# Second norm: variance from accumulated sums and ScalarE's squares; the later eight bias blocks on GpSimd

**Profiler page.** The page is one execution under the profiler, slowest core; times in us unless marked ns, Lnnn a source line. Parts: engine busy times, 40 slices in busy tenths (PEclk is TensorE's granted clock), DMA queues, the critical chain, the costliest instruction groups (busy, mean ns, idle before and its releaser), DMA issues.

```text
span 327.9 us, 12339 instructions
## 1 busy us (share of the span) xinstructions
PE 313.6 (96%) x4780; PEld 216.4 (66%) x4780; DVE 260.8 (80%) x661; ACT 167.9 (51%) x458; POOL 126.3 (39%) x208
## 2 busy tenths in 40 slices
PE   7789999999999999999999999999999999998994
PEld 3436656666666656566566566576567769898994
DVE  6878889666667899999999998946465558879996
ACT  2234655666666645646556456364325448643331
POOL 1068554000000455564333343425600006615896
PEclk9979999999999999999999999999999999999999
DMA  4963606254572264699391000000000000125212
GB/s 114 305 197 109 196 20 188 81 140 149 162 191 98 68 167 128 174 202 256 106 244 41 3 2 4 2 5 2 0 2 4 4 0 2 41 93 185 106 33 66
DMA packets 38697, 31.89 MB, mean 97 GB/s; under 512 B 4968, under 2 KB 36208, under 8 KB 38512
## 3 DMA queue, kind: packets, MB, share of 16 engines
q1 hardware_dynamic: 36064, 27.37, 29.8%
q0 software_dynamic: 1280, 3.15, 3.7%
q10 hardware_dynamic: 1296, 0.59, 0.7%
HBM read 23.40 MB, written 7.70 MB: 95 GB/s over the span
## 4 chain that ended last, share of the span: by engine, by line
PE 75%; DVE 9%; issue 7%; POOL 5%; ACT 2%; DMA 1%; POOLq 0%; DVEq 0%; ACTq 0%
PE ps L1311 9%; PE ps L1274 9%; PE ps L1328 9%; PE ps L1284 3%; PE ps L1227 3%; PE ps L1248 3%; PE ps L1361 3%; PE ps L1240 3%; PE ps L1399 3%; PE ps L1698 2%; PE ps L1417 2%; PE ps L1437 2%; PE ps L1218 2%; PE ps L1344 2%; POOL room L913 2%
## 5 line engine op out<-in xcount | busy, mean ns | idle before, releaser
L969 ACT ACTIVATE pT<-ps 128x512 f32<-128x512 f32 x128 | 73.6, 608 | 79.1 <-PE ps L1284 79.1
L837 POOL TENSOR_TENSOR rstd<-veps,minus_half 128x1 f32<-128x1 f32 x32 | 18.6, 583 | 107.9 <-DVE veps L452 107.8
L487 DVE TENSOR_REDUCE m_pad<-ps 128x8 f32<-128x1024 f32 x32 | 39.0, 1220 | 13.0 <-PE ps L1311 12.8
L463 DVE TENSOR_TENSOR p_sb<-qk_sb,heads 128x512 f32<-128x512 f32 x64 | 44.9, 703 | 0.9 <-ACT qk_sb L984 0.5
L490 DVE TENSOR_REDUCE m_pad<-ps 128x8 f32<-128x1024 f32 x32 | 38.8, 1213 | 0.0
L1311 PE MATMUL ps<-p_sb,qk_sb 32*128 32x512 f32 x256 | 37.2, 651 | 0.0
L1274 PE MATMUL ps<-p_sb,qk_sb 32*128 32x512 f32 x256 | 37.1, 650 | 0.0
L1328 PE MATMUL ps<-pT,p_sb 128*32 128x128 f32 x1024 | 34.6, 276 | 0.2 <-issue 0.2
L1698 PE MATMUL ps<-mexp,pT 128*128 128x128 f32 x256 | 31.9, 278 | 1.2 <-DVE pT L784 1.0
L1284 PE MATMUL ps<-mT,negsel 32*128 32x128 f32 x512 | 31.3, 358 | 0.0
L1698 PEld LDWEIGHTS ps<-mexp,pT 128*128 128x128 f32 x256 | 29.9, 192 | 2.0 <-DVE pT L784 1.8
(11 more groups left out here) (203 smaller groups left out, 676.8 us busy)
## 6 DMA issues: line engine op xcount, KB each, us to landing
room<-mask_rows SPq DMA_DIRECT2D x32, 128.0 KB, 3.9
wkv_sb<-wkv SPq DMA_DIRECT2D x23, 128.0 KB
kv_sorted<-room SPq DMA_DIRECT2D x5, 512.0 KB, 3.7
w1t_sb<-w1t SPq DMA_DIRECT2D x8, 256.0 KB, 4.2
w_sb<-w SPq DMA_DIRECT2D x8, 256.0 KB, 4.6
kv_sb<-hot_rows SPq DMA_DIRECT2D x4, 512.0 KB, 5.2
ctx_sorted<-room SPq DMA_DIRECT2D x1, 1472.0 KB, 10.2
tk<-fside SPq DMA_DIRECT2D x1, 1024.0 KB
```

The costliest lines, as they stand in the source:

```text
L463: return dve.tensor_tensor(dst, rows.unsqueeze(1).broadcast_to([128, QUADS, S]), heads[:, 0, :].unsqueeze(2).broadcast_to([128, QUADS, S]) ...
L487: dve.tensor_reduce(m4[:, 0:2, 0:QUADS], ps[:, 0:2, :].rearrange("p g (j k) -> p g j k", j=QUADS), AX.X, ALU.max).then_inc(s["max_low"], 1)
L837: pool.tensor_tensor(rstd[:, :], veps[:, :], minus_half[:, :], ALU.pow)\
L969: act.activation(pT[:, t % 2, g, :, :], quad[4 + g], ACT.Exp).then_inc(s["exped"], 1)
```

**Old kernel.**

- median of 3 runs: 330.23 us (329.94 to 330.6)
- profiled execution: 329.83 us, span 327.9 us
- TensorE busy: 313.6 us (96%)
- VectorE busy: 260.8 us (80%)
- ScalarE busy: 167.9 us (51%)
- GpSimd busy: 126.3 us (39%)
- mean granted TensorE clock: 0.994

**Task.**

```python
def _ln(x, g, b, eps=1e-05):
    mu = jnp.mean(x, -1, keepdims=True)
    v = jnp.mean((x - mu) ** 2, -1, keepdims=True)
    return (x - mu) * jax.lax.rsqrt(v + eps) * g + b

def _moe(x, wg, w1, b1, w2, b2):          # E = 8 experts, top 1, capacity 256
    gates = jax.nn.softmax(xf @ wg, axis=-1)
    idx = jnp.argmax(gates, axis=-1)
    ...
    h = jnp.einsum('ecd,edf->ecf', disp, w1) + b1[:, None, :]
    y = (jnp.einsum('ecf,efd->ecd', h, w2) + b2[:, None, :]).reshape(E * cap, D)
    return jnp.where(keep[:, None], gate_val[:, None] * y[...], 0.0).reshape(L, N, D)

y1 = _ln(x + _mha(x, in_proj_w, in_proj_b, out_proj_w, out_proj_b), ln1_g, ln1_b)
y2 = _ln(y1 + _moe(y1, wg, w1, b1, w2, b2), ln2_g, ln2_b)
return x + y2
```

**Modification.** For rows 0 to 11 the second norm no longer uses the statistics instructions. The instruction that makes z also accumulates its sum (`zsum`); ScalarE makes sum - 128 z (`less_rows`) and then the sum of its scaled squares (`row_squares`, new), and VectorE forms 128 times that plus 128 x 128 x eps for a pair (`squares_variance`, new), one row later in its order than `pair_variance` stood. Rows 12 to 15 keep the statistics. The bias blocks 8 to 15 move from ScalarE to GpSimd (`late_block`): six after `y1_row(13)`, one after each of the last two `y1_row`. The load of `w_out` signals `xw_in` and no longer a semaphore of its own.

```diff
         st16 = sb("st16", [128, B, 6])
         mv16 = sb("mv16", [128, B, 2])
         ve16 = sb("ve16", [128, B])
+        zsum = sb("zsum", [128, B])
+        zsquares = sb("zsquares", [128, B])
+        offs = sb("offs", [128, 2, D])
         half16 = sb("half16", [128, B])
         rs16 = sb("rs16", [128, B])
         spare = wkv_sb[:, :, :].rearrange("p e n -> p (e n)")
...
             sp.dma_start(ctx_sorted.rearrange("(t p) d -> p t d", p=128),
                          zeros.unsqueeze(1).broadcast_to([128, SORT_TILES, D])).then_inc(s["zero_rows"], 16)
             sp.dma_start(x_sb[:, 4:B, :], x[4:B].rearrange("b s d -> s b d")).then_inc(s["x_rest_in"], 16)
-            sp.dma_start(w_out_sb[:, 0, :], w_out).then_inc(s["attn_w_in"], 16)
+            sp.dma_start(w_out_sb[:, 0, :], w_out).then_inc(s["xw_in"], 16)
             def bucket_weights(i):
                 for t in tiles_of(i):
...
             def pair_variance(b, k):
-                dve.wait_ge(s["st_step"], B * (k + 1) + b + 1)
+                dve.wait_ge(s["st_step"], B * (k + 1) + b + 1 - (B - 4) * k)
                 for a in (b - 1, b):
                     dve.bn_aggr(mv16[:, a, :], st16[:, a, :]).then_inc(s["mv_step"], 1)
-                dve.wait_ge(s["mv_step"], B * (k + 1) + b + 1)
+                dve.wait_ge(s["mv_step"], B * (k + 1) + b + 1 - (B - 4) * k)
                 dve.tensor_scalar(ve16[:, b - 1:b + 1], mv16[:, b - 1:b + 1, 1], EPS, None, ALU.add)\
                     .then_inc(s["ve_ready"], 1)
+            def squares_variance(b):
+
+                dve.wait_ge(s["squared"], b + 1)
+                dve.tensor_scalar(ve16[:, b - 1:b + 1], zsquares[:, b - 1:b + 1], float(D), EPS * D * D, ALU.mult, ALU.add)\
+                    .then_inc(s["ve_ready"], 1)
+
             def last_variance(b):
-                dve.wait_ge(s["st_step"], 2 * B + b + 1)
+                dve.wait_ge(s["st_step"], B + b + 5)
                 dve.bn_aggr(mv16[:, b, :], st16[:, b, :]).then_inc(s["mv_step"], 1)
-                dve.wait_ge(s["mv_step"], 2 * B + b + 1)
+                dve.wait_ge(s["mv_step"], B + b + 5)
                 dve.tensor_scalar(ve16[:, b:b + 1], mv16[:, b:b + 1, 1], EPS, None, ALU.add)\
                    .then_inc(s["ve_ready"], 1)
             def z_scaled(b, k, scale):
-                dve.wait_ge(s["mv_step"], B * (k + 1) + b + 1)
+                dve.wait_ge(s["mv_step"], B * (k + 1) + b + 1 - (B - 4) * k)
                 src = bank[b % 4][:, 0:D] if k == 0 else z16[:, b, :]
                 dve.scalar_tensor_tensor(z16[:, b, :], src, mv16[:, b, 0:1], scale, ALU.subtract, ALU.mult)\
                    .then_inc(s["w_ready"], 1)
...
                         dve.wait_ge(s["gate_ready"], 2)
                     dve.wait_ge(s["ffn_done"], b + 1)
                     dve.wait_ge(s["y1_ready"], b + 1)
-                    dve.scalar_tensor_tensor(z16[:, b, :], bank[4 + b % 2][:, 0:D], gate[:, b:b + 1], y1[:, b, :],
-                                             ALU.mult, ALU.add).then_inc(s["z_ready"], 1)
-                    z_stats(b, 1)
-                    if b % 2 and b < B - 2:
+                    if b < B - 4:
+                        dve.scalar_tensor_tensor(z16[:, b, :], bank[4 + b % 2][:, 0:D], gate[:, b:b + 1], y1[:, b, :],
+                                                 ALU.mult, ALU.add, accum_out=zsum[:, b:b + 1]).then_inc(s["z_ready"], 1)
+                    else:
+                        dve.scalar_tensor_tensor(z16[:, b, :], bank[4 + b % 2][:, 0:D], gate[:, b:b + 1], y1[:, b, :],
+                                                 ALU.mult, ALU.add).then_inc(s["z_ready"], 1)
+                        z_stats(b, 1)
+                    if b % 2 == 0 and 2 <= b <= B - 4:
+                        squares_variance(b - 1)
+                    if b == B - 3:
                         pair_variance(b, 1)
                     if b == B - 2:
                         last_variance(b)
...
                 if i >= 3:
                     y1_row(2 * i - 6)
                     y1_row(2 * i - 5)
-            for b in range(B - 6, B):
+            def late_block(b):
+
+                if b == B // 2:
+                    pool.wait_ge(s["crep_copied"], 1)
+                pool.tensor_scalar(cblk[:, b, :], crep[:, :], batchof[:, b:b + 1], None, ALU.mult)\
+                    .then_inc(s["late_blocks"], 1)
+
+            for b in range(B - 6, B - 2):
                 y1_row(b)
+            for b in range(B // 2, B - 2):
+                late_block(b)
+            for b in range(B - 2, B):
+                y1_row(b)
+                late_block(b)
             def last_power(b):
                 pool.wait_ge(s["ve_ready"], B + B // 2 + b - (B // 2 - 1) + 1)
                 pool.tensor_tensor(rs16[:, b:b + 1], ve16[:, b:b + 1], half16[:, 0:1], ALU.pow).then_inc(s["rs_ready"], 1)
...
             def less_rows(b):
-                act.wait_ge(s["mv_step"], 2 * B + 2 * (b // 2) + 2)
-                act.activation(z16[:, b, :], z16[:, b, :], ACT.Identity, scale=-1.0, bias=mv16[:, b, 0:1])\
+                act.wait_ge(s["z_ready"], b + 1)
+                act.activation(z16[:, b, :], z16[:, b, :], ACT.Identity, scale=-float(D), bias=zsum[:, b:b + 1])\
                    .then_inc(s["c_ready"], 1)
+
+            def row_squares(b):
+
+                act.wait_ge(s["c_ready"], b + 1)
+                if b >= 2:
+                    act.wait_ge(s["squared"], b - 1)
+                act.activation(offs[:, b % 2, :], z16[:, b, :], ACT.Square, scale=1.0 / D, accum_out=zsquares[:, b:b + 1])\
+                   .then_inc(s["squared"], 1)
             def by_root(b):
...
                 if b == 14:
                     turned_picks_exact(0)
                     gate_exps(0)
-            for b in range(8, B):
-                bias_block(b)
             turned_picks(1)
             turned_picks_exact(1)
             gate_exps(1)
             for i in range(B // 2 - 2):
                 for b in (2 * i, 2 * i + 1):
                     less_rows(b)
+                for b in (2 * i, 2 * i + 1):
+                    row_squares(b)
                 for b in (2 * i, 2 * i + 1):
                     by_root(b)
             for b in (B - 4, B - 3):
...
             def project_out(t):
                 pe.wait_ge(s["fT_copied"], t + 1)
                 if t == 0:
-                    pe.wait_ge(s["attn_w_in"], 16)
+                    pe.wait_ge(s["xw_in"], 16)
                 if t == B:
-                    pe.wait_ge(s["xw_in"], 48)
+                    pe.wait_ge(s["xw_in"], 64)
                 pe.wait_ge(s["exped"], min(4 * t + 14, 4 * T))
                 if t >= 1:
                     pe.wait_ge(s["resid_done"], t)
...
                     pe.wait_ge(s["y1T_copied"], 13 + b)
                 else:
                     pe.wait_ge(s["z_ready"], b - 1)
-                pe.wait_ge(s["cblk_ready"], b + 1)
+                if b < B // 2:
+                    pe.wait_ge(s["cblk_ready"], b + 1)
+                else:
+                    pe.wait_ge(s["late_blocks"], b - B // 2 + 1)
                 if b == 0:
                     pe.wait_ge(s["pickT_copied"], 2)
                 if b == B // 2:
```

More of the change, by code:

```diff
@@ L200, in decoder_kernel @@
             buckets_ready scattered sorted_in sorted_more_in sorted_rest_in wkv_even wkv_odd srtT_done srtT_copied kvs_done kvs_copied kvs_even_stored
-            kvs_odd_stored kv_in_0 kv_in_1 kv_in_2 kv_in_3 kv_in_4 kv_in_5 kv_in_6 kv_in_7 times_in x_in x_more_in x_rest_in wqkv_in attn_w_in ctx_in xw_in
+            kvs_odd_stored kv_in_0 kv_in_1 kv_in_2 kv_in_3 kv_in_4 kv_in_5 kv_in_6 kv_in_7 times_in x_in x_more_in x_rest_in wqkv_in  ctx_in xw_in
             ffn_w_in experts_in ones_ready wq_ready w_ffq_ready bn_step veps_ready pow_done xn_ready xT_done xnT_copied
@@ L210, in decoder_kernel @@
             f_exped f_den_done f_ln_done f_rden_ready f_pv_done aT_ready f_proj_done z_ready w_ready y1_ready
-            y1T_done y1T_copied logits_done route_step shifted gexp_ready pick_ready gate_ready place_done
-            pickT_done pickT_copied picks_clear cblk_ready y1_rooted c_ready u_ready out_step last_rows pair_summed pair_rows hot_out hot_in_2 hot_in_3 hot_in_4 hot_in_5 hot_in_6 hot_in_7 xb_ready hot_done gated ffn_done out_rows""".split()
+            y1T_done y1T_copied logits_done route_step shifted gexp_ready pick_ready gate_ready late_blocks place_done
+            pickT_done pickT_copied picks_clear cblk_ready y1_rooted c_ready squared u_ready out_step last_rows pair_summed pair_rows hot_out hot_in_2 hot_in_3 hot_in_4 hot_in_5 hot_in_6 hot_in_7 xb_ready hot_done gated ffn_done out_rows""".split()
         assert len(names) == len(set(names))
@@ L633, in _ @@
                 if p == B - 4:
-                    dve.wait_ge(s["xw_in"], 48)
+                    dve.wait_ge(s["xw_in"], 64)
                     dve.tensor_scalar(wq_sb[:, :], wq_sb[:, :], HD ** -0.5, None, ALU.mult)\
@@ L862, in add_bo @@
```

(2 more changed lines are left out.)

**Predicted.** Three engines were nearly full in the last stage, and GpSimd's chain ended last. Its second power 4 us later, less 1.5 for thinner VectorE stream and slack and 1.3 for the faster end, left about 1.2: 331.4 us, 329.9 to 333.2.

**After the run.** The kernel now needs 0.51% more time.

The changed kernel takes 331.96 us (median of 10 runs, 331.39 to 332.61), the kernel before in the same comparison 330.4 us (329.66 to 330.83). The ratio is 1.0051, with a 95% interval of 1.0039 to 1.0063: 1.7 us slower.

A forecast was written before the change was run, and what follows sets the result against it.

The forecast's parts named there:

- slower as the likeliest case: Whole kernel: chance 0.66 of slower, 0.18 of within 0.2%, 0.16 of faster by over 0.2%.
- the trip over ScalarE: Last stage: VectorE waits after row 2 for ScalarE's squares; GpSimd's second power starts near 302.5 us instead of 298.65.
- GpSimd carries the delay to the end: GpSimd, busy 14.5 of the 16 us behind 301, keeps most of the 4 us as backlog; about 1.2 us stays.
- a thinner VectorE stream and earlier slack: Last stage: a VectorE stream without the statistics, and earlier slack, take 1.5 us off the 4 us delay.
- a fast end: GpSimd's output work behind the last wide multiply takes about half the time, 0.46 us against 843 ns; 1.3 us back.
- TensorE turns little of VectorE's relief into speed: Last stage: some 5 us leaves VectorE, but TensorE, busy 7.83 of 8 us from 309 to 317, can use little.
- moving the bias blocks gains nothing: The blocks leave ScalarE where it waited 2.32 us for the turned picks anyway, so no gain.

**Why the prediction was right in its sum, and where it was off.**

**Outcome.** Forecast was 331.4 us, in a range of 329.9 to 333.2, with slower as the likeliest case; measured were 331.96 us, ratio 1.0051 (1.0039 to 1.0063). The nearness of the sum is in part luck: the delay was 0.6 us smaller than forecast, and 1.1 us less of it came back.

**The main cause.** ScalarE can't make the squares of rows 0 and 1 before it has turned the picks of the second half. VectorE, which now needs them, stood idle for 2.28 us, until 297.40 us, and the variances of rows 2 to 11 stand one row later in its order. GpSimd's second power so started at 301.89 us instead of 298.65, 3.4 us later counted from the stage's first product, and from there GpSimd worked without a wait to the end. With VectorE's first wait for the squares moved one row later, and nothing else changed, the kernel took 330.4 us against 332.0 us for the new variance with its bias blocks on ScalarE, both against 330.1 us for the kernel before; the second power came 1.19 us earlier in the profile, and so did the end.

**That the trip over ScalarE delays VectorE and GpSimd: right.** Forecast were squares done near 297.7 us, the wide multiply near 298, the second power near 302.5; the trace has 297.37, 297.48 and 301.89. The two squares were estimated at 0.35 us each; each took 0.30 us and 0.19 us for reading the accumulator, overlapped to 0.68 us for both.

**That GpSimd carries the delay to the end: right, though not only by its own queue.** Without its multiply by g2 in rows 8 to 11, work that stands behind its last wait, the changed kernel took 330.69 us (ratio 1.0007 to the full kernel before), the kernel before 329.96 us (0.9981): the difference fell from 1.7 us to between 0.7 and 0.9 us, so about half of the loss is this work. The other half reaches the end through VectorE, whose last variance began 0.75 us later in the stage. Without GpSimd's multiply by g2 in rows 0 to 3 instead, it began where it had before the change (38.13 for 38.12 us into the stage), so this half too comes from GpSimd's late powers. With rows 0 to 3 kept on the statistics instructions TensorE's last product began 0.50 us earlier in the stage than before, and the kernel was still slower, 331.2 us.

**The size of the delay and of what comes back: off.** The forecast took 4 us and gave 2.8 back: 1.5 for a thinner VectorE stream and earlier slack, 1.3 for a fast end. Measured in the stage were 3.38 us, and 1.7 came back: 0.91 us between the second and the third power, mostly the 0.83 us that GpSimd had waited before the third power in the kernel before, and 0.80 us from there to the last power, against 1.3 for the fast end. The step that failed is the thinner stream. GpSimd's powers, multiplies and subtractions of the second norm took 26.0 us (8.7 + 8.3 + 7.9 + 1.1), before the change 25.9 us (6.7 + 10.1 + 7.9 + 1.2). GpSimd's operations are long where they meet VectorE's wide multiplies, and none of those was removed; the statistics that went had not been in its way (in the kernel before, a subtraction of GpSimd took its free 0.46 us at 311.63 us, under the statistics that ran from 311.53 to 311.82). The subtractions became 1.8 us shorter and the powers 2.0 us longer: four of the seven powers of pairs took 1.59 us or more, two before. Each of the four began 0.13 to 0.39 us behind the start of a wide multiply.

The Trainium skill, page "SBUF — State Buffer", section "Who interferes with whom", says that a VectorE instruction with two inputs in SBUF contends with a GpSimd instruction that reads SBUF, and that issue order decides who blocks. The trace agrees: a power that started 0.17 us behind a wide multiply (301.89 against 301.72 us) took 1.59 us where a free one took 0.69, and a wide multiply that started 0.02 us behind a GpSimd subtraction (318.87 against 318.85 us) took 1.51 us instead of 1.22.

**That TensorE turns little of VectorE's relief into speed: right, and it even lost.** VectorE was 5.0 us less busy over the span; the forecast's 5 us counted only what goes and left out twelve reads of the accumulator, 1.0 us in all. TensorE's stretch from 309 to 317 us was already 7.83 of 8 us busy before. Its last product began 0.56 us later in the stage, but not for the first stall: that made it wait 0.99 us at 299.08 us, and by the thirteenth of the sixteen rows only 0.13 us of the lateness was left. It came back as VectorE waited 0.62 and 0.70 us (at 314.37 and 318.79 us) for squares.

**That moving the bias blocks gains nothing: right.** With them back on ScalarE the kernel took 332.0 us, ratio 1.0052 (1.0036 to 1.0068).

**What the forecast left out.** Two things. The first is a loop. ScalarE's program makes the squares of a pair only after it has scaled the pair before by its root, and for that it waits for GpSimd's power (2.56 us at 316.90 us). So GpSimd's lateness goes on to the squares, to VectorE, and to TensorE's last products. Without GpSimd's multiply by g2 in rows 0 to 3 the two waits of VectorE were gone, and TensorE's last product began 34.78 us into the stage instead of 35.54 (34.98 before the change).

The second: the variance one row later costs without the stall too. With rows 0 to 3 on statistics the second power came on time, but GpSimd then waited 2.12 us for the first variance from squares, and the ratio was 1.0028 (1.0009 to 1.0046). This kernel had been expected back at the time before. What part the later order has in the loss once the stall is gone stays open: with the first wait moved the ratio was 1.0007 (0.9988 to 1.0026).

**What to carry to other kernels.**

Moving part of a reduction to an engine with time to spare turns one instruction stream into a round trip. Before counting the busy time saved, look at what the helping engine is waiting for in program order when the first request comes, and place the wait for its answer where it is already there: here one row later was worth 1.6 us by the medians (1.2 us in the profile). Look also at what stands ahead of the help in that engine's order later on: here each pair's squares stood behind a wait for the engine that the variance was meant to feed.

When a queue works without a pause to the end, the start of its work behind its last wait sets the end. Work removed ahead of that wait mostly turns into waiting (four operations gave 0.4 to 0.5 us, not clear of noise), work removed behind it counts (four like operations gave 1.5 us, until the next limit).

**What the runs showed of the hardware.**

- A sum accumulated beside an operation shows as an instruction of its own: 0.19 us on ScalarE behind a square of 0.30 us, 0.08 us on VectorE behind the 0.34 us that make z. The statistics instruction that they replace took 0.29 us. The Trainium skill, page "VectorE: DVE Perf Modes", section "Two Vector instructions with no wait between them", says that an operation which also writes out its accumulator is two instructions; the trace agrees for VectorE, and shows the same on ScalarE.
- GpSimd's bias blocks took 0.61 us each and were not stretched where they ran beside a wide multiply that read PSUM: six in 3.59 us from 285.23 us, while that multiply ran until 286.29. GpSimd's subtraction of 0.46 us took 1.32 to 1.51 us beside the wide multiplies that read SBUF.
